# Value sums three tiles behind the scores, with moved splits, product rows and a residual on VectorE

### What does this kernel compute?

```python
x = layernorm(x + self_attention(x))                    # 56 rows of 128
q = (x @ Wq).reshape(B, Nq, 8, 64)                      # cross-attention
k = (context @ Wk).reshape(B, 1500, 8, 64)
v = (context @ Wv).reshape(B, 1500, 8, 64)
attn = softmax(einsum('bihd,bjhd->bhij', q, k) * 64 ** -0.5)
x = layernorm(x + einsum('bhij,bjhd->bihd', attn, v).reshape(B, Nq, 512) @ Wo + bo)
y = sum(w_per_expert[:, e:e+1] * ((silu(x @ w_gate[e]) * (x @ w_up[e])) @ w_down[e]) for e in range(8))
x = layernorm(x + y + (silu(x @ ws_gate) * (x @ ws_up)) @ ws_down)
```

### What was edited?

The lag of `sums` behind `scores` goes from four tiles to three, and `save`, which empties `ps_u`, from step 4 to step 3. The queries of the first pair are split in four parts and not in three. In the prologue the S4 and O items of the second pair move behind the row maxima of batch 0, six of the filler matmuls go, and `prod_vo`, `v` and `w` items are placed anew. The self-attention's mask copies go from VectorE to ScalarE. For the first pair the two residual additions of the last layer norm (`x_ln`, `r_ln`) are made by VectorE and not by an identity matmul.

```diff
-Q_PARTS = (((0, 2), (2, 4), (4, 8)), ((0, 4), (4, 8)))
+Q_PARTS = (((0, 2), (2, 4), (4, 6), (6, 8)), ((0, 4), (4, 8)))
...
-        ("S2", 1), ("S7", 0), ("prod_vo", 0), ("S8", 0, 0), ("S8", 0, 1), ("max", 0, 0), ("S3", 1, 0), ("max", 0, 1),
-        ("xq_lo", 0, 0), ("prod_vo", 1), ("prod_vo", 2), ("prod_vo", 3), ("vo_out", 0))
-
-    between = {2: [("S8", 0, 2), ("S3", 1, 1), ("xq_lo", 0, 1), ("v", 0, 0)], 3: [("w", 0)], 4: [("S3", 1, 2), ("v", 0, 1)],
-               5: [("S3", 1, 3)],
-               6: [("prod_vo", 4), ("prod_vo", 5), ("v", 0, 2)],
-               7: [("S4", 1, 0), ("S4", 1, 1), ("S4", 1, 2), ("S4", 1, 3)],
-               8: [("ct", 1, 0), ("prod_vo", 6), ("prod_vo", 7), ("vo_out", 1)], 9: [("w", 1), ("fill", 2, 1)],
-               10: [("ct", 1, 1), ("fill", 2, 1)], 11: [("xq_lo", 0, 2), ("fill", 1, 1)]}
+        ("prod_vo", 0), ("S2", 1), ("S7", 0), ("prod_vo", 1), ("S8", 0, 0), ("S8", 0, 1), ("v", 0, 0), ("max", 0, 0),
+        ("S3", 1, 0), ("max", 0, 1), ("xq_lo", 0, 0), ("prod_vo", 2))
+
+    between = {2: [("S8", 0, 2), ("xq_lo", 0, 1)], 3: [("S3", 1, 1)], 4: [("prod_vo", 3), ("vo_out", 0), ("w", 0)],
+               5: [("S8", 0, 3), ("xq_lo", 0, 2)], 6: [("S3", 1, 2), ("v", 0, 1)], 7: [("S3", 1, 3), ("xq_lo", 0, 3)],
+               8: [("prod_vo", 4), ("prod_vo", 5), ("v", 0, 2)], 9: [("prod_vo", 6), ("ct", 1, 0)],
+               10: [("prod_vo", 7), ("vo_out", 1), ("ct", 1, 1)], 11: [("fill", 1, 1)]}
     for k in range(2, MAXES):
         add(("max", 0, k), *between.get(k, ()))
-    add(("max", 1, 0), ("fill", 2, 1), ("max", 1, 1), ("mrow", 0), ("O", 1), ("fill", 1, 1), ("max", 1, 2))
+    add(("max", 1, 0), ("fill", 1, 1), ("mrow", 0))
+    groups("S4", 1, 0, 1, 2, 3)
+    add(("max", 1, 1), ("w", 1), ("ct", 1, 2))
-    first_pace = (2, 1, 1, 1, 1, 1, 1, 1, 0, 1, 1, 1)
-    maxes = [(n, k) for n in range(1, B) for k in range(MAXES)][3:]
+    first_pace = (1, 1, 1, 1, 1, 1, 2, 1, 1, 1, 1, 1)
+    maxes = [(n, k) for n in range(1, B) for k in range(MAXES)][2:]
...
-            if t == 4 and n:
+            if t == 3 and n:
                 add(("save", n - 1))
...
-            if t == 5:
+            if t == 4:
                 add(("sums", n, 0))
-            if t >= 5 or t < 4 and n:
-                add(("sums", n, t - 4) if t >= 5 else ("sums", n - 1, NT - 4 + t))
+            if t >= 4 or t < 3 and n:
+                add(("sums", n, t - 3) if t >= 4 else ("sums", n - 1, NT - 3 + t))
...
-    add(("lo", B - 1, USES - 1), ("sums", B - 1, 8), ("sums", B - 1, 9), ("gu", 0), ("gu", 1), ("sums", B - 1, 10),
+    add(("lo", B - 1, USES - 1), ("sums", B - 1, 9), ("gu", 0), ("gu", 1), ("sums", B - 1, 10),
...
                 if j == 2 * UNITS - 1:
-                    pe.wait_ge(out_set, 1)
+                    pe.wait_ge(r_set, 3)
...
-                        if half:
-                            pe.wait_ge(r_set, p + 1)
+                        if half and p:
+                            pe.wait_ge(r_set, 4)
                             mm(last_bank, ident[0:PT, 0:PT], r_ln[p][:, :], start=False, stop=False, skip_group_check=True)
...
-                        if first:
+                        if first and p:
                             mm(dst[:, 0:C], ident[0:PT, 0:PT], x_ln[p][:, :], start=False, stop=False,
...
             def last(item, p):
 
                 dve.wait_ge(down_done, UNITS * (p + 1))
-                statistics(norm(item), p, last_bank)
+                if p == 0:
+                    tt(r_ln[0][:, :], last_bank, r_ln[0][:, :], ALU.add).then_inc(r_set, 1)
+                    dve.wait_ge(r_set, 3)
+                statistics(norm(item), p, last_bank if p else r_ln[0][:, :])
 
             def early(item, p):
 
                 dve.wait_ge(down_done, UNITS * (p + 1) - 1)
-                reduce(r_ln[p][:, :], y_banks[p].rearrange("p (k c) -> p c k", k=2), AX.X, ALU.add).then_inc(r_set, 1)
+                if p:
+                    reduce(r_ln[1][:, :], y_banks[1].rearrange("p (k c) -> p c k", k=2), AX.X, ALU.add).then_inc(r_set, 1)
+                    return
+                for half, other in ((0, x_ln[0]), (1, r_ln[0])):
+                    tt(r_ln[0][:, :], y_banks[0][:, half * C:(half + 1) * C], other[:, :], ALU.add).then_inc(r_set, 1)
+                    dve.wait_ge(r_set, half + 1)
```

More of the change, by code:

```diff
@@ L76, in groups @@
         add(*((name, p, g) for g in gs))
-    add(("masks", 0), ("fill", 8, 0), ("S0k", 0), ("k_low", 0), ("S0q", 0), ("q_low", 0, 0), ("q_low", 0, 1),
-        ("v_self", 0), ("masks", 1), ("S0k", 1), ("S0q", 1), ("S1", 0, 0), ("S1", 0, 1), ("S1", 0, 2), ("S1", 0, 3),
+    add(("masks", 0), ("fill", 8, 0), ("S0k", 0), ("k_low", 0), ("masks", 1), ("S0q", 0), ("q_low", 0, 0),
+        ("q_low", 0, 1), ("v_self", 0), ("masks", 2), ("S0k", 1), ("S0q", 1), ("S1", 0, 0), ("S1", 0, 1), ("S1", 0, 2), ("S1", 0, 3),
         ("T", 0, 0), ("fill", 1, 3), ("T", 0, 1), ("fill", 1, 3), ("T", 0, 2), ("ct", 0, 0), ("S2", 0), ("k_low", 1),
@@ L88, in schedule @@
         ("S6", 0), ("stats1", 0), ("S1", 1, 3), ("prod_qk", 5), ("prod_qk", 6), ("prod_qk", 7), ("qk_out", 1), ("x1", 0),
-        ("S2", 1), ("S7", 0), ("prod_vo", 0), ("S8", 0, 0), ("S8", 0, 1), ("max", 0, 0), ("S3", 1, 0), ("max", 0, 1),
-        ("xq_lo", 0, 0), ("prod_vo", 1), ("prod_vo", 2), ("prod_vo", 3), ("vo_out", 0))
-    between = {2: [("S8", 0, 2), ("S3", 1, 1), ("xq_lo", 0, 1), ("v", 0, 0)], 3: [("w", 0)], 4: [("S3", 1, 2), ("v", 0, 1)],
-               5: [("S3", 1, 3)],
-               6: [("prod_vo", 4), ("prod_vo", 5), ("v", 0, 2)],
-               7: [("S4", 1, 0), ("S4", 1, 1), ("S4", 1, 2), ("S4", 1, 3)],
-               8: [("ct", 1, 0), ("prod_vo", 6), ("prod_vo", 7), ("vo_out", 1)], 9: [("w", 1), ("fill", 2, 1)],
-               10: [("ct", 1, 1), ("fill", 2, 1)], 11: [("xq_lo", 0, 2), ("fill", 1, 1)]}
+        ("prod_vo", 0), ("S2", 1), ("S7", 0), ("prod_vo", 1), ("S8", 0, 0), ("S8", 0, 1), ("v", 0, 0), ("max", 0, 0),
[4 more added lines that the diff above has]
+               10: [("prod_vo", 7), ("vo_out", 1), ("ct", 1, 1)], 11: [("fill", 1, 1)]}
     for k in range(2, MAXES):
         add(("max", 0, k), *between.get(k, ()))
-    add(("max", 1, 0), ("fill", 2, 1), ("max", 1, 1), ("mrow", 0), ("O", 1), ("fill", 1, 1), ("max", 1, 2))
-    first_pace = (2, 1, 1, 1, 1, 1, 1, 1, 0, 1, 1, 1)
-    maxes = [(n, k) for n in range(1, B) for k in range(MAXES)][3:]
+    add(("max", 1, 0), ("fill", 1, 1), ("mrow", 0))
[3 more added lines that the diff above has]
+    maxes = [(n, k) for n in range(1, B) for k in range(MAXES)][2:]
     lane = {(n, 10): [("mrow", n + 1)] for n in range(B - 1)}
-    lane |= {(0, 1): [("S5", 1)], (0, 3): [("S6", 1), ("stats1", 1)], (0, 6): [("S7", 1)],
+    lane |= {(0, 0): [("O", 1)], (0, 2): [("S5", 1)], (0, 3): [("S6", 1), ("stats1", 1)], (0, 6): [("S7", 1)],
              (0, 8): [("S8", 1, 0)], (0, 9): [("xq_lo", 1, 0)],
@@ L114, in schedule @@
              (3, 11): [("gate", 0, 2)]}
-    weights = {(0, 3): 2, (0, 10): 3, (1, 1): 4, (1, 10): 5, (2, 1): 6, (2, 6): 7, (2, 10): 8}
+    weights = {(0, 7): 2, (0, 11): 3, (1, 1): 4, (1, 10): 5, (2, 1): 6, (2, 6): 7, (2, 10): 8}
     for n in range(B):
@@ L133, in schedule @@
             del maxes[:count]
-            if t == 5:
+            if t == 4:
                 add(("sums", n, 0))
-            if t >= 5 or t < 4 and n:
-                add(("sums", n, t - 4) if t >= 5 else ("sums", n - 1, NT - 4 + t))
+            if t >= 4 or t < 3 and n:
+                add(("sums", n, t - 3) if t >= 4 else ("sums", n - 1, NT - 3 + t))
             if t == 0 and 0 < n < B - 1:
                 add(("ct", n + 1, 2))
-            if (n, t) == (0, 2):
-                add(("ct", 1, 2))
             if t in (6, 8) and n + 2 < B:
@@ L887, in masks @@
             def masks(item, m):
-                if m:
+                if m == 0:
                     act.wait_ge(cst_ld, 16)
+                    copy(ident_b[:, :], ident[:, 0:PT]).then_inc(masks_set, 1)
+                elif m == 1:
+                    copy(mask_b[:, 0, :, :], over(cst[0:PT, None, 128:128 + PT], [PT, SJ, PT])).then_inc(masks_set, 1)
+                else:
                     copy(mask_b[:, 1, :, :], over(cst[0:PT, None, 128 + PT:128 + 2 * PT], [PT, SJ, PT]))\
@@ L945, in free @@
                 return lane_free[turn(item)[0]]
[L947 to L951, removed]
             def q_low(item, p, part):
@@ L1131, in last @@
                 dve.wait_ge(down_done, UNITS * (p + 1))
-                statistics(norm(item), p, last_bank)
+                if p == 0:
+                    tt(r_ln[0][:, :], last_bank, r_ln[0][:, :], ALU.add).then_inc(r_set, 1)
+                    dve.wait_ge(r_set, 3)
+                statistics(norm(item), p, last_bank if p else r_ln[0][:, :])
             def early(item, p):
                 dve.wait_ge(down_done, UNITS * (p + 1) - 1)
```

(7 more changed lines are left out.)

### What did one profiled run look like?

The page is one execution under the profiler, slowest core; times in us unless marked ns, Lnnn a source line. Parts: engine busy times, 40 slices in busy tenths (PEclk is TensorE's granted clock), DMA queues, the critical chain, the costliest instruction groups (busy, mean ns, idle before and its releaser), DMA issues.

```text
span 149.7 us, 2235 instructions; the slowest of 8 cores (147.4 to 149.7 us)
## 1 busy us (share of the span) xinstructions
PE 136.3 (91%) x748; PEld 106.4 (71%) x749; DVE 106.6 (71%) x218; ACT 91.5 (61%) x165; POOL 69.2 (46%) x68
## 2 busy tenths in 40 slices
PE   6998989999976999999999999989999989789970
PEld 2864667446755888888888888878878778578860
DVE  0787566879699686878988885875685986936542
ACT  3554425971892898887998879565785235313520
POOL 8826320797197399738998477130400014001001
PEclk9999999999999999999999999999999999959998
DMA  4899941035623110750006400000000000000000
GB/s 123 176 255 161 196 162 49 2 105 145 202 75 105 51 48 32 202 186 3 0 30 186 149 4 0 0 0 0 0 0 4 0 2 2 0 0 9 11 0 15
DMA packets 4675, 10.07 MB, mean 67 GB/s; under 512 B 660, under 2 KB 2884, under 8 KB 4664
## 3 DMA queue, kind: packets, MB, share of 16 engines
q1 hardware_dynamic: 4520, 9.78, 24.9%
q10 hardware_dynamic: 144, 0.15, 0.5%
HBM read 9.81 MB, written 0.11 MB: 66 GB/s over the span
## 4 chain that ended last, share of the span: by engine, by line
PE 65%; DVE 20%; issue 9%; ACT 3%; POOLq 0%; POOL 0%; DVEq 0%; ACTq 0%
PE ps_u L713 7%; PE ps_a L677 6%; PE ps_u L715 6%; PE ps_u L714 6%; PE ps_b L698 5%; PE ps_b L699 5%; PE ps_b L700 5%; DVE mx L1030 4%; DVE p_lo L1038 3%; PE ps_a L780 2%; DVE m_pl L976 2%; DVE r_ln L1055 2%; PE ps_b L665 2%; PE ps_a L731 2%; PE ps_a L733 1%
## 5 line engine op out<-in xcount | busy, mean ns | idle before, releaser
L1030 DVE TENSOR_REDUCE mx<-ps_a 112x1 f32<-112x500 f32 x48 | 31.9, 674 | 10.8 <-PE ps_a L677 10.6
L1038 DVE TENSOR_TENSOR p_lo<-p_whole,p_hi 125x896 fp32r<-125x896 f32 x24 | 30.4, 1267 | 2.6 <-ACT p_whole L902 2.6
L900 ACT ACTIVATE p_hi<-ps_b 125x896 fp32r<-125x896 f32 x24 | 22.1, 921 | 15.9 <-PE ps_b L700 15.6
L1192 POOL TENSOR_TENSOR ct_lo<-ct_raw,ct_hi 96x500 fp32r<-96x500 f32 x12 | 19.8, 1653 | 11.5 <-ACT ct_hi L796 11.5
L1171 POOL TENSOR_TENSOR rstd<-mv,nhalf 112x1 f32<-112x1 f32 x6 | 4.9, 817 | 39.2 <-DVE mv L996 39.2
L902 ACT ACTIVATE p_whole<-ps_b 125x896 f32<-125x896 f32 x24 | 21.9, 914 | 0.0
L1198 POOL TENSOR_TENSOR v_lo<-v_raw,v_hi 125x384 fp32r<-125x384 f32 x12 | 14.4, 1202 | 16.1 <-ACT v_hi L796 15.9
L677 PE MATMUL ps_a<-ct_hi,xq_hi 96*112 96x500 f32 x48 | 20.0, 421 | 1.7 <-DVE mx L1030 1.7
L713 PE MATMUL ps_u<-p_hi,v_hi 125*97 125x448 f32 x48 | 18.3, 381 | 1.6 <-DVE p_lo L1038 1.2
L698 PE MATMUL ps_b<-xq_hi,ct_hi 97*125 97x448 f32 x48 | 17.6, 368 | 0.0
L699 PE MATMUL ps_b<-xq_lo,ct_hi 96*125 96x448 f32 x48 | 17.6, 367 | 0.0
(11 more groups left out here) (241 smaller groups left out, 292.6 us busy)
## 6 DMA issues: line engine op xcount, KB each, us to landing
w_raw<-in_w_all SPq DMA_DIRECT2D x9, 384.0 KB, 7.1
ct_raw<-in_ctx_t SPq DMA_DIRECT2D x12, 187.5 KB, 7.0
v_raw<-in_ctx_n SPq DMA_DIRECT2D x4, 562.5 KB
p_whole<-in_x_wqk SPq DMA_DIRECT2D x1, 448.0 KB, 7.2
p_whole<-in_x_wvo SPq DMA_DIRECT2D x1, 448.0 KB, 9.3
cst<-in_consts SPq DMA_DIRECT2D x1, 180.0 KB, 3.3
sw<-in_s_w ACTq DMA_DIRECT2D x1, 147.5 KB, 3.1
xt<-in_x_t SPq DMA_DIRECT2D x1, 112.0 KB, 3.4
```

What stands on the lines that cost most here:

```text
L900: act_f(p_hi[use % 3][0:KT, :, :], src, ACT.Exp, scale=X_SCALE)
L1030: reduce(mx[:, r, chunk:chunk + 1], ps_a[k % 2][0:PT, 0:CHUNK], AX.X, ALU.max).then_inc(a_max, 1)
L1038: tt(p_lo[use % 3][0:KT, :, :], p_raw[use % 2][0:KT, :, :], bits(p_hi[use % 3][0:KT, :, :]), ALU.subtract).then_inc(plo_set, 1)
L1192: ptt(ct_lo[:, s, cols], ct_raw[0:CX, c, :], bits(ct_hi[0:CX, s, cols]), ALU.subtract)\
```

### What were the times without the change?

| | |
|---|---|
| time, median of 3 runs | 152.18 us (152.09 to 152.33) |
| profiled execution | 151.45 us, span of its slowest core 149.7 us |
| spans of the eight cores | 147.4 to 149.7 us |
| busy: TensorE, VectorE, ScalarE, GpSimd | 91%, 71%, 61%, 46% of the span |
| TensorE busy, 52 to 70 and 70 to 90 us | 18.00 of 18 us, 20.00 of 20 us |
| TensorE busy, 20 to 52 us (prologue's end and batch 0) | 28.47 of 32 us |
| TensorE busy, 122 to 140 us (experts), granted clock | 16.40 of 18 us, 0.91 |

### Did it help?

Slower: a run takes 4.9% more time than it did.

The changed kernel takes 159.45 us (158.6 to 160.37, four runs) beside 152.20 us before: the ratio on record is 1.0492, with a 95% interval of 1.0454 to 1.0529 (the two medians alone give 1.048). It is slower by about 7.3 us. The profiled execution took 159.37 us, and the spans of its cores are 155.6 to 157.6 us.

A forecast was written before the change was run, and what follows sets the result against it. TensorE was taken to set the time in the middle, 52 to 90 us. A cost of 7.3 us against gains of 4.8 us made it about 2.4 us slower: 154.5 us, range 150.6 to 157.8 us.

The forecast's parts named there:

- the sums would come before the low half that they need: Batches, even tiles: TensorE reaches the sums one step sooner, 0.43 us before the low half ends, 1.08 us if stretched.
- VectorE could not run ahead: Batches: VectorE cannot start the low half sooner, its maximum waits for TensorE's matmul; a stall moves the next low half too.
- the stretch before the scores: Before the scores VectorE waits on matmuls between its maxima; later S4 and fewer fills take 1.5 us off.
- the first pair's end: Experts: TensorE drops the early-sum wait (1.60 us) and residual product (0.59 us); the clock stays up (1.1 us).
- the wait and the products: First pair's end: TensorE no longer waits 1.60 us for the early sum, nor runs the 0.59 us residual product.
- the clock: First pair's end: the granted clock, which falls right after the early-sum wait, should stay up, an estimated 1.1 us gain.
- Cost: 7.3 us: All batches and the tail: total loss from TensorE waiting for late low halves, 7.3 us.
- batch 0 (with the tail): Batch 0 and the tail: waits add an estimated 0.8 us.
- batches 1 and 2: Batches 1 and 2: seven waits for low halves at about 0.65 us, 4.5 us.
- batch 3: Batch 3, without maxima: low half 0.33 us late, five or six waits, one made longer by output rows' work, 2 us.
- The strongest way to the other side: Stalls let ScalarE and VectorE catch up; waits shrink to 2 us, gains hold, 149.4 us; chance of faster 0.25.

### Why was the prediction right in its direction and wrong in its size?

The main cause of the outcome is the lag of three tiles. It makes TensorE wait for the low halves of the probabilities, 8.4 us in 15 waits where 1.2 us stood before. With the lag alone put back to four, everything else changed, the kernel took 147.08 us instead of 159.45; with the lag alone changed in the old kernel it took 159.39 us, beside 151.74 us for the old kernel.

The prediction said that the sums would come before the low half that they need: right. It computed from the old trace that the low half would be 0.43 us late when undisturbed and 1.08 us when stretched, and so 0.65 us on average. It also said that VectorE could not run ahead, since the maximum in front of the low half waits for TensorE's own matmul: shown too. With each low half moved in front of that maximum, and nothing else, the waits fell to 1.2 us and the time to 152.17 us.

It said that the stretch before the scores and the first pair's end would give 1.5 and 3.3 us. The sum is right: with the lag back at four the other edits are worth 4.7 us. Its parts are right in part by luck. The scores start only 0.9 us earlier, and batch 0, of which this gain said nothing, is 1.1 us shorter. The residual on VectorE alone is worth 3.1 us, near the 3.3; of these the wait and the products hold 1.5 us (2.2 forecast) and the clock 1.6 us (1.1 forecast). In the old kernel the experts took 37.0 us on the four cores whose granted clock stayed at 1.00, and 38.6 us on the four with 0.91 from 122 to 140 us; with this edit alone they took 35.5 us on all.

The step that failed is the size of the waits' cost, "Cost: 7.3 us". It is 10.8 us on the median core (12 us in the time), worked out as the batches of the changed kernel less those of the same kernel with the lag at four:

| term | predicted | measured |
|---|---|---|
| batch 0 (with the tail) | 0.8 | 3.1 |
| batches 1 and 2 | 4.5 | 6.6 |
| batch 3 | 2 | 1.1 |

In the profiled executions the difference of the time to the median comes from the slowest core, whose scores began at 36.68 us in the changed kernel, 2 us behind the median core, while the latest core with the lag at four began at 35.03.

Two terms were too small. The first is batch 0, which was put down as an afterthought: an estimate of 0.8 us together with the tail (the last sums, beside the first experts), with no row behind it. The experts, where the tail lies, differ by 0.1 us, so the miss is in batch 0. Four of the fifteen waits lie there, at 0.52, 0.18, 0.68 and 1.04 us, for low halves that were not stretched (1.05 to 1.08 us): the same tight order, since batch 0 has maxima too.

The second is batch 1: 4.5 us, where batch 2 cost 2.1. That is near half of the 4.5 us forecast for the two together, and the two batches had eight waits where seven were counted, so the price of an ordinary wait was about right. What was missing is one low half that took 3.28 us, for which TensorE waited 1.67 us. It began while GpSimd's context subtraction ran, and ended 0.95 us after the weight subtraction that followed. With the two weight splits put back to their old steps batch 1 went from 22.45 to 20.74 us, and the kernel from 159.45 to 156.77 us. With four tiles of lag low halves of 2.04 and 2.00 us stood in the same batch, and no sum waited for them. The Trainium skill's page "SBUF — State Buffer", section "SBUF: two separate sides", says that VectorE with two SBUF inputs and GpSimd share a port pair, which one instruction holds to its end while the other is blocked. The trace agrees: 3.28 us is about the rest of the first subtraction (0.54), all of the second (1.83) and 0.95 us, near an undisturbed low half (1.08).

One term was too large: batch 3 had three waits (0.77, 0.38 and 0.18 us) and not five or six.

An ordinary wait costs more than the idle time that the trace shows, though this is no part of the miss. The trace gives 0.31 or 0.32 us of idle, but two steps then take 3.47 instead of 2.91 us. Idle is counted from the end of a matmul, 0.37 to 0.39 us after its start, while in a full stream the next one starts 0.20 to 0.22 us after it; and the first matmul behind a wait is followed only after 0.28 us. Of the Trainium skill, the page "TensorE: Matmul & The Clock Gate", section "Step-by-step: what each phase is for", says that a matmul standing alone cannot hide its drain, and that in a stream the drain overlaps the next one's fill. The trace agrees, with these numbers.

The strongest way to the other side, that stalls would let VectorE catch up and the waits shrink to 2 us, did not come true: the low halves did run shorter (1193 against 1267 ns on average), but the waits are 8.4 us. VectorE's idle time before the maxima grew from 10.8 to 19.1 us, but it lies before the maximum's matmul, where the low half cannot use it.

### What carries over to other kernels?

Before a consumer is moved one step closer to its producer, lay the producer's end beside the consumer's new slot for each phase of the loop, the warm-up too, and look whether the producer stands in its queue behind something that the consumer's engine makes: then the slack of that engine is of no use, and a reorder of its queue can take back much of the loss (here 7.3 of some 12 us; the reorder with a lag of four was not run). Price a wait on TensorE by the lengthening of the step and not by the idle time shown (0.56 against 0.32 us). Look at every core before you say what a wait does to the clock: the slowest one may not show it. A gain tested together with a loss can vanish from sight: this change holds one of 4.7 us.

### What did the runs show of the hardware that was not expected?

The same wait lowered the granted clock on some cores and not on others. In batch 1 of the changed kernel all eight cores waited 1.65 to 1.68 us for the long low half. On three of them the clock was then 0.50, which is 1.2 of 2.4 GHz, and batch 1 lasted 23.7 to 23.9 us; on the other five it stayed at 1.00, and batch 1 lasted 22.4 us. Core 2 is one of the three; the last two lines are core 7, the slowest, whose page has 9 in every slice of the clock:

```profile
65.30 0.45 PE L711 MATMUL ps_u<-p_hi,v_hi 125*97 125x448 f32 x1 [1.66 <-DVE p_lo L1034]
...
66.24 0.57 PE L711 MATMUL ps_u<-p_hi,v_hi 125*97 125x448 f32 x1
...
68.44 0.44 PE L711 MATMUL ps_u<-p_hi,v_hi 125*97 125x448 f32 x1 [1.67 <-DVE p_lo L1034]
...
69.13 0.37 PE L711 MATMUL ps_u<-p_hi,v_hi 125*97 125x448 f32 x1
```

In the old kernel the wait of 1.60 us in the experts did the same on four of eight cores: expert matmuls of 0.63 us instead of 0.40, and experts 1.6 us longer. With the low half ahead of the maximum a wait of 1.8 us in batch 0 did it on four of eight, 1.6 us as well. The order of the instructions and the length of the wait are the same on all cores; what decides is open.

The low halves were shorter on average with the lag of three (1193 against 1267 ns), although TensorE waited for them: their length tells nothing of whether they are on the path.
